# Attention and FFN kernel: three steps of TensorE handed to DMA, SyncE, ScalarE and GpSimd

## The diff under test

Three pieces of work leave PE. (1) ACT and POOL split the inputs of a block while they lie in rows (into the scratch `gy`), and two DMA transposes turn the parts into `xc_h`/`xc_l` or `odd_h`/`odd_l`; ACT does its part in the first step of a quad, ahead of `v_h`, POOL behind its shift of the scores, where DVE did the low part before. (2) The quantised middle `g_q` is turned into `g_T` by one DMA transpose, without PE and ACT. (3) `f_block` is copied by four DMAs of 64x64 float32 into `factors`, without PE's spread and DVE's copy. SP issues all of these in its one queue. The blocks of the first tile and the last FFN blocks keep the code that they had. The diff, cut to its core:

```diff
-        c_in = sb("c_in", [P, 2, DIM], F32)
-        xn = sb("xn", [P, 2, DIM], F32)
+        inputs = sb("inputs", [P, 2, 2 * DIM], F32)
+        xn, c_in = inputs[:, :, 0:DIM], inputs[:, :, DIM:2 * DIM]
...
+        split_h, split_l = (gy[:, i * DIM:(i + 1) * DIM].bitcast(F16) for i in range(2))
...
+                def spread_factors(b, block_turn, u):
+                    if b.exists(n_blocks) and b.first >= BLOCKS:
+                        need(sp, fb_done, b, n_blocks)
+                        for i in range(2):
+                            at = (block_turn.value % 2) * TILE + u * P + i * SEQ
+                            for half in range(2):
+                                sp.dma_start(factors[half * SEQ:(half + 1) * SEQ, at:at + SEQ],
+                                             f_block[i * SEQ:(i + 1) * SEQ, :]).then_inc(f_spread, 16)
+
+                def turn_inputs(b, block_turn, u):
+                    if b.exists(n_blocks):
+                        if block_turn.first >= 2:
+                            sp.wait_ge(k_mm, HEADS * (block_turn.value - 1))
+                        for dst, src, ready, done in zip(inputs_of(block_turn.first), (split_h, split_l), (xc_hi, xc_lo), (xh_turned, xl_turned)):
+                            need(sp, ready, b, n_blocks)
+                            sp.dma_start_transpose(dst[:, u, :, :], src[:]).then_inc(done, 16)
+
+                def turn_mid(b):
+                    if b.exists(n_blocks):
+                        need(sp, gq_done, b, n_blocks)
+                        need(sp, fl2_mm, b + -1, n_blocks)
+                        sp.dma_start_transpose(g_T.rearrange("p (c t) -> p c t", t=P), g_q).then_inc(g_turned, 16)
+
                 def body(turn):
                     for u in range(BLOCKS):
+                        spread_factors(*block_of(turn, u, 3))
+                        turn_inputs(*block_of(turn, u, 4))
                         turn_probs(at_tile(turn, 8, 2 * u - 1))
+                        turn_mid(block_of(turn, u, -7)[0])
...
-                            need(pe, xc_lo, at_tile(turn, BLOCKS, BLOCKS - 1), n_blocks)
+                            if turn.first == 0:
+                                pe.wait_ge(xc_lo, BLOCKS)
+                            else:
+                                pe.wait_ge(xh_turned, turned_count(at_tile(turn, BLOCKS, BLOCKS - 1)))
+                                pe.wait_ge(xl_turned, turned_count(at_tile(turn, BLOCKS, BLOCKS - 1)))
...
-                def turn_inputs(b, u, bank_p=bank_prep):
+                def gram_block(b, u, bank_p=bank_prep):
+
                     if not b.exists(n_blocks):
                         return
-                    need(pe, xn_done, b, n_blocks)
-                    pe.wait_ge(c_loaded[u], quarter_count(b, u))
+                    if b.first < BLOCKS:
+                        need(pe, xc_lo, b, n_blocks)
+                        pe.wait_ge(gram_lo, 2 * len(GRAM_PARTS))
+                    else:
+                        pe.wait_ge(xh_turned, turned_count(b))
+                        pe.wait_ge(xl_turned, turned_count(b))
                     if b.first > BLOCKS:
-                        need(pe, fs_done, b + -1, n_blocks)
-                    for i in range(2 * KC):
-                        src = (norm, context)[i // KC](b, u)
-                        mm = pe.transpose(bank_p[:, i * P:(i + 1) * P], src[:, (i % KC) * P:(i % KC + 1) * P], ident[:])
-                    mm.then_inc(xc_mm, 1)
-
-                def gram_block(b, u, bank_p=bank_prep):
-
-
-                    if not b.exists(n_blocks):
-                        return
-                    need(pe, xc_lo, b, n_blocks)
-                    if b.first < BLOCKS:
-                        pe.wait_ge(gram_lo, 2 * len(GRAM_PARTS))
+                        need(pe, fb_done, b + -1, n_blocks)
                     if b.first == BLOCKS - 1:
...
-                def spread_factors(b, bank_p=bank_prep):
-
-                    if b.exists(n_blocks):
-                        need(pe, fb_done, b, n_blocks)
-                        for i in range(2):
-                            mm = pe.matmul(bank_p[:, i * SEQ:(i + 1) * SEQ], spread[:, i, :], f_block[:],
-                                           start=True, stop=True)
-                        mm.then_inc(fs_mm, 1)
...
-                def ff_turn_mid(b, up_before):
+                def ff_down(b, up_before):
                     if b.exists(n_blocks):
-                        need(pe, gq_done, b, n_blocks)
-
+                        need(pe, g_turned, b, n_blocks, 16)
                         need(pe, up_done, up_before, n_blocks, 2)
                         need(pe, out_step, b + -1, n_blocks, OUT_STEPS, 1)
-                        dst = bank_ff[:].bitcast(BF16)
-                        for c in range(FC):
-                            mm = pe.transpose(dst[:, c * P:(c + 1) * P], g_q[:, c * P:(c + 1) * P], ident_b[:])
-                        mm.then_inc(ft2_mm, 1)
-
-                def ff_down(b):
-                    if b.exists(n_blocks):
-                        need(pe, gT_done, b, n_blocks)
                         for c in range(FC):
                             mm = pe.matmul(bank_ff[:, 0:DIM], g_T[:, c * P:(c + 1) * P], w2T[:, c, :],
...
                         q_project(turn, n, j)
-                        if late_slot(turn, j) == 1:
-                            turn_inputs(Item(BLOCKS), 0)
                         head_scores(n + -1, at_tile(turn, 8, (j - 1) // 2), (j - 1) % 2)
-                        if s == 0 and late_slot(turn, j) != 0:
-                            spread_factors(ahead + -1)
                         if late_slot(turn, j) == 2:
                             first_key_factors()
                         value_block(turn, n, u, s)
                         head_values(n + -4, at_tile(turn, 8, j // 2 - 2), at_tile(turn, HEADS, QUAD * u - 1),
                                     product_bank(j, "a"), (u - 1) % 2, s)
                         out_block(n + -8, at_tile(turn, HEADS, QUAD * u - 5), product_bank(j, "o"), (u - 2) % 4, s)
-                        if s == 0 and late_slot(turn, j) != 0:
-                            turn_inputs(ahead, u)
                         if s == 0:
                             ff_up(fresh + -1, 0)
+                        if j == gram_slot(turn, u):
+                            gram_block(ahead, u)
                         if s == 1:
-                            gram_block(ahead, u)
                             ff_up(fresh + -1, 1)
-                        if s == 2:
-                            ff_turn_mid(fresh + -2, fresh + -1)
                         if s == 3:
                             key_factors(ahead)
-                            ff_down(fresh + -2)
+                            ff_down(fresh + -2, fresh + -1)
...
-                        if late_slot(turn, j) == 1:
-                            inputs_high(turn, Item(BLOCKS), 0)
+                        if s == 0 and late_slot(turn, j) != 0:
+                            inputs_high(block_of(turn, u, 4)[0], u)
...
-                        if s == 0 and late_slot(turn, j) != 0:
-                            inputs_high(turn, block_of(turn, u, 4)[0], u)
-                        b = fresh + -2
-                        if s == 2 and b.exists(n_blocks):
-                            need(act, ft2_mm, b, n_blocks)
-                            act.activation(g_T[:], bank_ff[:].bitcast(BF16), ACT.Identity).then_inc(gT_done, 1)
...
-                def inputs_high(turn, b, u, bank_p=bank_prep):
+                def inputs_high(b, u):
                     if b.exists(n_blocks):
-                        need(act, xc_mm, b, n_blocks)
-                        act.activation(inputs_of(b.first // BLOCKS)[0][:, u, :, :].rearrange("p s t -> p (s t)"), bank_p[:],
-                                       ACT.Identity).then_inc(xc_hi, 1)
+                        need(act, xn_done, b, n_blocks)
+                        act.wait_ge(c_loaded[u], quarter_count(b, u))
+                        if b.first > BLOCKS:
+                            act.wait_ge(xh_turned, turned_count(b + -1))
+                            need(act, gy_step, b + -1, n_blocks, GY_STEPS, 3)
+                        else:
+                            act.wait_ge(gy_step, 3 * BLOCKS)
+                        act.activation(split_h[:], both_inputs(b, u), ACT.Identity).then_inc(xc_hi, 1)
...
+                def inputs_low(b, u):
+                    if b.exists(n_blocks):
+                        need(pool, xc_hi, b, n_blocks)
+                        if b.first > BLOCKS:
+                            pool.wait_ge(xl_turned, turned_count(b + -1))
+                        pool.tensor_tensor(split_l[:], both_inputs(b, u), split_h[:], ALU.subtract).then_inc(xc_lo, 1)
...
+                        if late_slot(turn, j) == 1:
+                            inputs_low(Item(BLOCKS), 0)
+                        if s == 0 and late_slot(turn, j) != 0:
```

(73 more changed lines are left out.)

## The program it belongs to

```python
x = x + _L0_xattn_ref(_layernorm(x, axis=-1), ctx_2048, ...)
#   q = rms_norm(x @ q_w + q_b, nq_s);  k_img = rms_norm(ctx @ ki_w + ki_b, nki_s)
#   v_img = ctx @ vi_w + vi_b;  out = sdpa(q, k_img, v_img) @ o_w + o_b
x = x + _L0_ffn_ref(_layernorm(x, axis=-1), ...)
#   h = mx_layernorm(bf16_round(x)); h = mx_linear(h, W1, b1)
#   h = mx_gelu(h);                  h = mx_linear(h, W2, b2)      # mx_linear quantises h and W
```

## Where the time went without the edit

| | before |
|---|---|
| median of 3 runs | 1107.96 us (1107.81 to 1111.78) |
| the profiled execution: its time, its span | 1108.2 us, 1106.3 us |
| busy: PE | 1047.9 us (95%) |
| busy: DVE | 946.3 us (86%) |
| busy: POOL | 645.2 us (58%) |
| busy: ACT | 578.9 us (52%) |
| mean granted clock of PE | 0.986 of full speed |
| DMA queue q1, share of 16 engines | 25.5% |
| chain that ended last | PE 82%, DVE 9%, issue 2%, POOL 2%, ACT 1% |

### Its profile

How to read it: one execution, slowest core, us unless ns; L and a number is a source line. 1 busy time by engine, 2 the same in 40 slices (tenths; PEclk the granted TensorE clock), 3 DMA queues, 4 the chain that set the end, 5 groups by cost and what they waited for, 6 DMA issues and landing times.

```text
span 1106.3 us, 25765 instructions
## 1 busy us (share of the span) xinstructions
PE 1047.9 (95%) x10103; PEld 711.9 (64%) x10103; DVE 946.3 (86%) x2121; ACT 578.9 (52%) x877; POOL 645.2 (58%) x758
## 2 busy tenths in 40 slices
PE   7877999999999999999999999999999999999575
PEld 6644666666666666666666666666666666666443
DVE  6988987788888998889888998889888898888685
ACT  3543544455555555555455555555555555556144
POOL 2235543456676666666676666666676656665446
PEclk9999999999999999999999999999999999999779
DMA  9324212222212222122312322223222323221200
GB/s 357 125 63 87 44 35 49 49 49 49 46 37 49 54 49 52 36 54 54 45 40 48 54 50 45 43 54 54 49 39 45 44 45 42 41 42 27 44 1 34
DMA packets 156119, 61.47 MB, mean 56 GB/s; under 512 B 137104, under 2 KB 153056, under 8 KB 155488
## 3 DMA queue, kind: packets, MB, share of 16 engines
q1 hardware_dynamic: 155840, 59.79, 25.5%
q10 hardware_dynamic: 160, 0.04, 0.0%
HBM read 22.06 MB, written 4.19 MB: 24 GB/s over the span
## 4 chain that ended last, share of the span: by engine, by line
PE 82%; DVE 9%; issue 2%; POOL 2%; ACT 1%; DMA 0%; POOLq 0%; SPq 0%; DVEq 0%
PE bank L912 28%; PE bank L994 14%; PE bank L959 14%; PE bank L977 7%; PE bank L945 7%; PE bank L1026 2%; PE bank L1097 2%; PE bank L1116 2%; PE bank L1076 1%; PE bank L1009 1%; PE bank L1109 1%; PE bank L1195 1%; DVE k_l L1951 1%; DVE v_l L1729 0%; DVE a_l L1969 0%
## 5 line engine op out<-in xcount | busy, mean ns | idle before, releaser
L1339 ACT ACTIVATE q_h<-bank,vecs 128x512 f16<-128x512 f32 x128 | 88.0, 687 | 180.0 <-PE bank L912 179.7
L1969 DVE SCALAR_TENSOR_TENSOR a_l<-bank,vecs,a_h 128x512 f16<-128x512 f32 x124 | 92.6, 747 | 64.8 <-ACT a_h L1371 64.8
L994 PE MATMUL bank<-wo_h,a_h 128*128 128x256 f16 x480 | 130.7, 272 | 3.3 <-issue 0.5
L994 PE MATMUL bank<-wo_h,a_l 128*128 128x256 f16 x480 | 130.8, 272 | 0.0
L994 PE MATMUL bank<-wo_l,a_h 128*128 128x256 f16 x480 | 130.7, 272 | 0.0
L1563 POOL TENSOR_TENSOR scores<-scores,row_max 128x512 f32<-128x512 f32 x63 | 65.8, 1044 | 98.8 <-DVE row_max L1945 98.8
L977 PE MATMUL bank<-p_T,v_h 128*128 128x128 f16 x1024 | 101.6, 222 | 11.9 <-issue 11.9
L1357 ACT ACTIVATE v_h<-bank 128x512 f16<-128x512 f32 x128 | 74.9, 585 | 72.3 <-PE bank L959 72.3
L977 PEld LDWEIGHTS bank<-p_T,v_h 128*128 128x128 f16 x1024 | 83.9, 99 | 34.9 <-issue 13.5
L1729 DVE TENSOR_TENSOR v_l<-bank,v_h 128x512 f16<-128x512 f32 x128 | 87.8, 686 | 21.4 <-ACT v_h L1357 21.0
L1359 ACT ACTIVATE k_h<-bank,vecs 128x512 f16<-128x512 f32 x128 | 87.4, 683 | 33.0 <-PE bank L912 32.7
(11 more groups left out here) (397 smaller groups left out, 3348.8 us busy)
## 6 DMA issues: line engine op xcount, KB each, us to landing
x_ring<-in_x_dram SPq DMA_DIRECT2D x32, 128.0 KB, 2.4
c_in<-in_ctx_dram SPq DMA_DIRECT2D x30, 128.0 KB, 2.1
out_dram<-y_out SPq DMA_DIRECT2D x27, 128.0 KB, 1.7
raw_k<-in_L_xattn_ki_w_dram SPq DMA_DIRECT2D x4, 512.0 KB, 6.0
raw_q<-in_L_xattn_q_w_dram SPq DMA_DIRECT2D x4, 512.0 KB, 10.1
raw_v<-in_L_xattn_vi_w_dram SPq DMA_DIRECT2D x1, 2048.0 KB, 18.1
x_ring<-in_L_xattn_nq_s_dram SPq DMA_DIRECT2D x1, 1024.0 KB, 9.6
ff_area<-in_L_xattn_nki_s_dram SPq DMA_DIRECT2D x1, 1024.0 KB, 11.6
```

The lines of the kernel that those rows point to most:

```text
L994: mm = pe.matmul(bank_o[:, 0:DIM], a[:, quad % 2, h, s * P:(s + 1) * P], w[:, head * DIM:(head + 1) * DIM], start=h == 0 and i == 0, stop= ...
L1339: act.activation(q_h[:, j % 2, :, half], product_bank(j, "q")[:].rearrange("p (b t) -> p b t", t=SEQ), ACT.Identity, bias=vecs[:, j:j + 1] ...
L1969: dve.scalar_tensor_tensor(a_l[:, (u - 1) % 2, s, :], product_bank(j, "a")[:], value_bias(j), a_h[:, (u - 1) % 2, s, :], ALU.add, ALU.subt ...
```

## On the chip

Slower: a run takes 1.1% more time than it did.

The changed kernel takes 1122.01 us (median of 4 runs, 1118.98 to 1124.82), the kernel before 1108.73 us (1107.81 to 1111.78). The ratio is 1.0108, 95% interval 1.0084 to 1.0132: slower by 1.1%, which is clear of the noise and inside the 2% up to which the chances count a time as the same, where 1070 us was forecast.

A forecast was written before the change was run, and what follows sets the result against it. The prediction took TensorE, busy 95% of the span, to bound the kernel between start and tail. It summed 1108 - 42 us leaving TensorE + 4 us for new small stalls = 1070 us, range 1058 to 1090.

The forecast's parts named there:

- 42 us of work and waits: TensorE: spread matmuls 13.4 us, wait for f_block 5.2, FFN middle transposes 11.0, input transposes 12.3, leaving nearly one for one.
- from 200 to 1000 us it waited for VectorE's v_l only 0.3 us: Between start and tail: TensorE, busy 95% of the span, bounds the kernel until VectorE, busy 86%, holds it up.
- waits 77.7 us for row_max alone, so it has room: GpSimd: it gains about 1.04 us a block and has room for it, given its 77.7 us wait for row_max.
- I expect little of this to be seen: Added DMA transposes: one lands in 3.2 us; middle wanted some 16 us after quantising, inputs 8 us after splitting.
- The strongest way to the other side: SyncE's one queue delays turned inputs or middle; TensorE stands 3.2 us in each of 28 quads: 1156 us; slower 0.07.
- 36.7 us of TensorE's work by spacing: TensorE: spread matmuls 13.4 us over 28 blocks, FFN middle transposes 11.0 over 25, input transposes 12.3 over 28.
- a wait of 5.2 us: TensorE's wait for f_block, 5.2 us, was to go with the spread matmuls.
- VectorE's share was to stay near 86%: VectorE loses the low part and the factor copy, about as much in proportion, so its share stays near 86%.
- new small stalls: 4 us given back, as VectorE and TensorE would run closer together.

## Afterwards

### Why the prediction was wrong

It said that TensorE bounds the kernel, that 42 us of work and waits leave it nearly one for one, that GpSimd had room for 1.04 us more a block, and that the transfers would hardly be seen: 1070 us. The kernel took 1122.0 us, 13.3 us more than before. A quad below is four steps of the main loop, in which one block goes through the side work, and the regular part is 20 quads of equal length.

**The main cause.** GpSimd's new operation, the low part of a block's inputs (1.16 us), was put between its shift of the scores and its rounding of the FFN middle. That place lies in a ring of GpSimd, ScalarE and VectorE that sets the period of the loop: the product with 1/sum follows the roundings, ScalarE's probs_h waits for it (142.3 us from 200 to 1000 us, 83.7 before), v_h stands behind probs_h in ScalarE's order, and VectorE's v_l and a long gapless run of VectorE wait for v_h, until VectorE's row_max lets the next quad's shift start. The period went from 31.08 to 31.98 us, 18 us over 20 quads; the two ends of the kernel gave 1.35 us of it back in the profiled executions. With that one operation moved ahead of the shift, into an idle time of 1.5 us, the period was 30.85 us and the kernel took 1096.2 us, with the same transfers and the same work on every engine.

**The step that failed first: "from 200 to 1000 us it waited for VectorE's v_l only 0.3 us", so TensorE paces it.** Two things stood within half a per cent of the period: TensorE with 99.6% busy, and the ring with 31.06 us of a period of 31.08. A wait of 0.3 us said that TensorE was full, not that it was alone. The ring is shown as a pace-setter; whether TensorE alone would have held nearly the same period is not, since no run took work out of the ring and left all of TensorE's. With 52 us of matmuls left out of the kernel before and nothing else changed, the period was 31.06 us, the kernel fell by 7.7 us (1108.5 to 1100.9), all but 0.4 of it (by the profiled executions) in the start and the end, and the saved time became idle time of TensorE (30 us of 600). So in the regular part less work on TensorE was worth nothing, and the most that the change could win there was the 0.20 us a quad of VectorE's factor copy, the one thing on the ring that it removed: the turned FFN middle and the spread factors alone gave 31.08 - 30.85 = 0.23 us a quad.

**The step that failed second: "waits 77.7 us for row_max alone, so it has room".** GpSimd had room, but not at the place that it was given: idle time ahead of an operation says nothing of the time behind it. The idle time lies before the shift, the operation was put behind it, and everything behind it went back by 1.11 us. A spare subtraction at that place in the kernel before, with no part of the change, lengthened each quad by 1.23 us, the place it took (1.22), and the kernel to 1134.7 us.

**"I expect little of this to be seen", of the transfers: right in the regular part.** The turned middle and the spread factors alone gave 1093.6 us, 1.4% under the kernel before, at a period of 30.85 us; with all three parts, and the low part ahead of the shift, the period was 30.85 us too, so the transfers of the inputs cost nothing there. TensorE waited for a turned input once, 3.7 us, ahead of the regular part; no run isolates that one. The strongest way to the other side that was named (a transfer's landing of 3.2 us exposed in each quad) did not come; the loss came by a way that was not named.

**The sizes.** 36.7 us of TensorE's work by spacing and a wait of 5.2 us were to leave. The busy time fell by 27.2 us; it also counts the drain ahead of each new stop, so the two can't be compared closely. The wait of 5.2 us was two waits of 2.6 us in the start of the loop; it is gone in the changed kernel, and two new waits came there, told below. VectorE's share was to stay near 86% and was 82%. Four us were given back for new small stalls: from 250 to 850 us TensorE was idle 2.65 us before and 39.6 after.

The Trainium skill, page Perfetto Trace Analysis, section Identifying the Most-Contended Engine, calls matmul busy time a poor measure of how near TensorE is to its peak, and judges its headroom by the share of peak arithmetic and the busy share of the weight loads instead. The profile before had 64% for the weight loads and 86% for VectorE; by that reading VectorE was the fuller engine. The run with fewer matmuls agrees as far as TensorE goes: its 95% busy time was not what the period hung on. The same section has the engine of highest occupancy improved first; here 1.11 us a quad of GpSimd, at 58% of the span, set the outcome, and the measurement decides.

What stays open is the start, ahead of the regular part: in the profiled executions it gained 5.9 us with the turned middle and the spread factors alone and lost 1.1 us with all three parts. The gain is near the 5.2 us of waits for the factors, which neither of these two kernels has any more. But the kernel with all three parts has two waits of TensorE that the kernel before lacked: 3.1 us for VectorE's rk_diag, which ends at 75.7 us, and 3.7 us for a turned input, which ends at 93.3 us. Behind each of them the granted clock of TensorE was lower: 0.50 from 76 to 80 us (the level of 1.2 GHz) and 0.75 from 80 to 84, then 0.53 from 92 to 96 and 0.62 from 96 to 100. From 72 to 100 us its mean was 0.76, against 1.00 in the kernel before and in the one with two parts. So the waits and the lower clock came together, and no run parts them.

### What to carry to other kernels

When an engine is nearly full, look for a second pace-setter before pricing what leaves it: pick one operation that recurs, follow its releasers and its predecessors in program order back to itself, and compare the length of that ring with the period. Then put work that is handed to an engine with room into its idle time, ahead of the wait and not behind it: here one place in the order was worth 26 us. As the Trainium skill has it (Perfetto Trace Analysis, section Optimizing Scalar/DVE Operations), ScalarE or VectorE can cause bubbles on other engines without being saturated. This case agrees: VectorE was busy 82% of the span, and from 200 to 1000 us TensorE stood idle 35.0 us before the output projection, each time until 0.1 us after a q_l of VectorE.

### What the runs showed that was not expected

The chain of waits put 82% of the kernel before on TensorE and, with 43 us less of busy time on it, only 8%, for the same period (31.08 and 31.06 us): here the view stayed on the engine that had no idle time, and the ring of equal length did not show. VectorE's work repeats exactly, 539.42 and 539.43 us busy in 600 with and without the matmuls. The probabilities' transposes landed in 3.2 us (median) with 65 GB/s moved and with 48.
